# Pathway rows gathered during the first layer, by way of DRAM, and a clear of DRAM in 30 parts

### What is the reference?

```python
def _L1_cond_ref(x, pathway_ids, compartment_ids, time_steps, scale_type, ...):
    h = _ln(x, pw_g[pathway_ids], pw_b[pathway_ids])      # the pathway table
    h = _ln(h, cp_g[compartment_ids], cp_b[compartment_ids])
    t = _ln(x, tm_g[time_steps], tm_b[time_steps])
    m = x + _mlp_ln(memory_state, ...)[:, None, :]
...
    cat = jnp.concatenate([w[0]*h, w[1]*t, w[2]*m, w[3]*n, w[4]*r, w[5]*s], axis=-1)
    return _mlp_ln(cat, int_W1, int_b1, int_W2, int_b2, int_g, int_be)

x = x + _L0_ffn_ref(_L0_cond_ref(x, cond_512, ...), ...)
x = x + _L1_ffn_ref(_L1_cond_ref(x, ...), ...)            # top 2 of 8 experts
```

### What was edited?

The gathers are no longer made where the second layer needs them. One gather is issued in each of the steps 3 to 6 of each block of the first layer (`GATHER` = 3), so gather c = 4 b + k stands at g = 16 b + 3 + k. It goes into one of two staging tiles, `pw_row0` and `pw_row1`, in turn, and waits until the gather before the last has been stored from that tile. SyncE stores each tile to a new DRAM tensor `pw_rows` (128 KB), and loads the 512 KB of a block with one DMA into `pw`: block 0 at step 98, block b+1 at step `COND_AT[b]` + 3, after `pathway(b)`. The two clears become 30 parts of 9 rows for each partition, 585 KB each: eight at steps 8 to 15 of blocks 0 to 2, six in block 3. SyncE's loop therefore runs over all steps from 0 on, and the loads of x for blocks 4 to 7, `pm64`, `pm32`, `p2` and the first ids are issued in it. TensorE, VectorE and ScalarE keep their instructions and their order. The diff, with what only declares buffers and semaphores left out:

```diff
     0, 1, 2, 2, 3, 4, 4, 5, 6, 7, 8, 9, 10, 11, 12, 13, 14, 15, 15, 16, 16, 18)
 COND_AT = (102, 110, 118, 126, 136, 144, 152, 160)
 AW, MLP, TABLES, PARTS = 40, 89, 98, 129
+GATHER, CLEAR, CLEARS = 3, 8, 15
 
 TILES_AT = (150, 189)
 ADD_A, ADD_B = 14, MTILES + 4
...
+    pw_row = [at(J, 0, "pw_row0", [P, 2 * P]), at(O, 0, "pw_row1", [P, 2 * P])]
+    pw_rows = nc.dram_tensor("pw_rows", (NBATCH, P, 2 * P), F32, kind="Internal").ap()
...
             e.memset(tabT, 0.0).then_inc(*tab_zeroed.up(0, "tabT"))
             e.memset(bias_raw, 0.0).then_inc(*tab_zeroed.up(0, "bias"))
 
-        def fetch(b, half):
+        def gather(c):
             w.wait_ge(loaded["tok"], 16)
-            if b > 0:
-                w.wait_ge(*pn_pool.at(b - 1, "shifted"))
-            for j in (2 * half, 2 * half + 1):
-                c = TILES * b + j
-                e.indirect_dma_start(pw[:, j, :], None, ins["pw"], bass.IndirectOffsetOnAxis(
-                    ap=tok_ids[:, c:c + 1].bitcast(U32), axis=0)).then_inc(pw_loaded[b], 16)
+            if c >= 2:
+                w.wait_ge(pw_stored[c % 2], 16 * (c // 2))
+            e.indirect_dma_start(pw_row[c % 2], None, ins["pw"], bass.IndirectOffsetOnAxis(
+                ap=tok_ids[:, c:c + 1].bitcast(U32), axis=0)).then_inc(pw_gathered[c % 2], 16)
 
         def pathway(b):
             w.wait_ge(*norm_act.at(b, "n1z3"))
-            w.wait_ge(pw_loaded[b], 16 * TILES)
+            w.wait_ge(pw_loaded[b], 16)
             if b > 0:
                 w.wait_ge(*feat_pe.at(b - 1, "t0"))
             e.tensor_tensor(z2, z1, pw[:, :, 0:P], ALU.mult).then_inc(*pn_pool.up(b, "scaled"))
...
                 "p (t k) -> p t k", k=2)).then_inc(*rows_pool.up(b, "dest"))
 
         def sort(b, j):
-            w.wait_ge(rows_zeroed[b // GROUP], 16)
+            w.wait_ge(rows_zeroed[b // GROUP], 16 * CLEARS)
             w.wait_ge(*rows_pool.at(b, "dest"))
             w.wait_ge(*y_act.at(b, "second"))
             w.wait_ge(*pick_dve.at(b, "pos"))
...
                     if not av_on_dve(b, n):
                         av_product(b, n)
             due(g, VALS + 7, scale_values)
+            b, k = block_at(g, GATHER, TILES)
+            if b >= 0:
+                gather(TILES * b + k)
             if g == MLP:
                 tables_zeroed()
-            if g == TABLES:
-                w.wait_ge(*outs_pe.at(NBLK - 1, "outs"))
-                fetch(0, 0)
-                fetch(0, 1)
             cond_due(g, PN, pathway)
             cond_due(g, CHOOSE, rows)
             for j in range(TILES):
                 cond_due(g, SORT + j, lambda b: sort(b, j))
-            for half in range(2):
-                if g - PN - 1 - half in COND_AT[:-1]:
-                    fetch(COND_AT.index(g - PN - 1 - half) + 1, half)
             t = tile_at(g, 4)
             if t >= 0:
                 spread_results(t)
...
                 await_weight(w, c - len(stage))
             e.dma_start(stage[c % len(stage)][:, 0:width], w_src[which][:, first:first + width]).then_inc(w_loaded[c % len(stage)], 16)
 
+        def store_pathway(c):
+            w.wait_ge(pw_gathered[c % 2], 16 * (c // 2 + 1))
+            e.dma_start(pw_rows[c], pw_row[c % 2]).then_inc(pw_stored[c % 2], 16)
+
+        def load_pathway(b):
+            for k in range(2):
+                w.wait_ge(pw_stored[k], 16 * (TILES // 2) * (b + 1))
+            if b > 0:
+                w.wait_ge(*pn_pool.at(b - 1, "shifted"))
+            e.dma_start(pw, pw_rows[TILES * b:TILES * (b + 1)].rearrange("t p d -> p t d")).then_inc(pw_loaded[b], 16)
+
         def load_ids(b):
             if b > 1:
                 w.wait_ge(*feat_pe.at(b - 2, "mixed"))
             e.dma_start(ids[b % 2], ins["ids"][:, b * BLK:(b + 1) * BLK]).then_inc(ids_loaded[b % 2], 16)
 
-        def clear(group):
+        def clear(part):
+            group, k = divmod(part, CLEARS)
             w.wait_ge(*zeroed.at(0, "row"))
             n = SORTED_ROWS // P
-            e.dma_start(sorted_rows[group].rearrange("(p n) d -> p n d", n=n),
-                        zero_row.unsqueeze(1).broadcast_to([P, n, ROW])).then_inc(rows_zeroed[group], 16)
+            m = n // CLEARS
+            e.dma_start(sorted_rows[group].rearrange("(p n) d -> p n d", n=n)[:, m * k:m * (k + 1), :],
+                        zero_row.unsqueeze(1).broadcast_to([P, m, ROW])).then_inc(rows_zeroed[group], 16)
 
         def load_experts(n):
             w.wait_ge(*projected.at(NZ0 - 1, "z"))
...
         e.dma_start(tabs_raw, ins["tabs"]).then_inc(loaded["tabs"], 16)
         e.dma_start(idval, ins["c_idval"]).then_inc(loaded["idval"], 16)
         e.dma_start(tok_ids, ins["tok_ids"]).then_inc(loaded["tok"], 16)
-        for b in range(2, NBLK):
-            load_x(b)
-            if b == 3:
-                clear(0)
-            if b == 5:
-                clear(1)
-        w.wait_ge(*keys_pe.at(NBLK - 1, "keys"))
-        e.dma_start(pm64, ins["pm64"]).then_inc(loaded["pm64"], 16)
-        e.dma_start(pm32, ins["pm32"]).then_inc(loaded["pm32"], 16)
-        w.wait_ge(*outs_pe.at(NBLK - 1, "outs"))
-        e.dma_start(p2, ins["p2"]).then_inc(loaded["p2"], 16)
-        load_ids(0)
-        load_ids(1)
-        for g in range(MLP, END):
+        load_x(2)
+        load_x(3)
+        for g in range(END):
+            if g < TABLES and g % 16 == 0 and g // 16 + 4 < NBLK:
+                load_x(g // 16 + 4)
+            if g % 16 >= CLEAR and 8 * (g // 16) + g % 16 - CLEAR < 2 * CLEARS:
+                clear(8 * (g // 16) + g % 16 - CLEAR)
+            if g == MLP - 10:
+                w.wait_ge(*keys_pe.at(NBLK - 1, "keys"))
+                e.dma_start(pm64, ins["pm64"]).then_inc(loaded["pm64"], 16)
+                e.dma_start(pm32, ins["pm32"]).then_inc(loaded["pm32"], 16)
+            b, k = block_at(g, GATHER, TILES)
+            if b >= 0:
+                store_pathway(TILES * b + k)
+            if g == TABLES:
+                w.wait_ge(*outs_pe.at(NBLK - 1, "outs"))
+                load_pathway(0)
+                e.dma_start(p2, ins["p2"]).then_inc(loaded["p2"], 16)
+                load_ids(0)
+                load_ids(1)
+            if g - PN - 1 in COND_AT[:-1]:
+                load_pathway(COND_AT.index(g - PN - 1) + 1)
             if g == PARTS - 1:
                 for n in range(E1):
                     load_experts(n)
```

More of the change, by code:

```diff
@@ L356, in build @@
     ids_loaded = [semaphore(f"ids_loaded{k}") for k in range(2)]
+    pw_gathered = [semaphore(f"pw_gathered{k}") for k in range(2)]
+    pw_stored = [semaphore(f"pw_stored{k}") for k in range(2)]
     pw_loaded = [semaphore(f"pw_loaded{k}") for k in range(NBLK)]
```

### What did one profiled run look like?

How to read it: one execution, slowest core, us unless ns; L and a number is a source line. 1 busy time by engine, 2 the same in 40 slices (tenths; PEclk the granted TensorE clock), 3 DMA queues, 4 the chain that set the end, 5 groups by cost and what they waited for, 6 DMA issues and landing times.

```text
span 913.4 us, 12673 instructions
## 1 busy us (share of the span) xinstructions
PE 716.5 (78%) x3283; PEld 527.4 (58%) x3283; DVE 630.4 (69%) x1800; ACT 543.8 (60%) x1555; POOL 534.4 (59%) x489
## 2 busy tenths in 40 slices
PE   2122988999999999997999898767675875769991
PEld 1021766777777778775776776545453543546561
DVE  4788877889888898898887876746862533412432
ACT  5423443687877777775676876577663533436661
POOL 4927597784957839567653638425626445455552
PEclk9999999999999999999999999978896878979996
DMA  7799669920000000000100001511122111115425
GB/s 219 220 144 144 68 94 145 149 32 1 13 1 0 1 1 6 1 1 0 58 13 23 24 13 47 176 39 41 55 56 65 36 48 52 48 59 154 121 77 155
DMA packets 72486, 59.35 MB, mean 65 GB/s; under 512 B 5728, under 2 KB 65280, under 8 KB 72288
## 3 DMA queue, kind: packets, MB, share of 16 engines
q1 hardware_dynamic: 66336, 44.97, 27.1%
q0 software_dynamic: 6080, 13.58, 4.4%
HBM read 29.08 MB, written 29.44 MB: 64 GB/s over the span
## 4 chain that ended last, share of the span: by engine, by line
PE 47%; DVE 22%; issue 9%; POOL 8%; ACT 6%; another core or an unknown queue 5%; DMA 1%; SPq 1%; POOLq 0%; DVEq 0%; ACTq 0%
PE bank L626 6%; PE bank L627 6%; PE bank L867 5%; PE bank L633 5%; PE bank L544 5%; POOL av_l L1922 4%; PE bank L887 3%; DVE z_l L1167 2%; PE bank L615 2%; ACT terms L1731 2%; PE bank L685 2%; PE bank L687 2%; PE bank L686 2%; DVE osum_l L1048 1%
## 5 line engine op out<-in xcount | busy, mean ns | idle before, releaser
L1928 POOL TENSOR_TENSOR zl_l<-z_l,zh_l 128x512 fp32r<-128x512 f32 x128 | 166.5, 1305 | 120.0 <-ACT zh_l L1681 119.8
L1731 ACT ACTIVATE terms<-bank,w_out_l 128x128 f32<-128x128 f32 x512 | 164.5, 501 | 82.6 <-PE bank L687 66.1
L1922 POOL TENSOR_TENSOR av_l<-sc_l,kd_l 128x512 f32<-128x512 f32 x124 | 150.8, 1248 | 36.6 <-ACT sc_l L1624 31.6
L626 PE MATMUL bank<-zh_l,wqkvhi_l 128*128 128x512 f32 x384 | 154.3, 402 | 2.3 <-ACT qT_l L1690 2.3
L627 PE MATMUL bank<-zh_l,wqkvlo_l 128*128 128x512 f32 x384 | 151.9, 396 | 0.0
L1985 POOL DMA_INDIRECT planes<-res_l,dest_l x78 | 76.3, 978 | 79.5 <-ACT res_l L1848 38.4
L633 PE MATMUL bank<-zl_l,wqkvhi_l 128*128 128x512 f32 x384 | 112.8, 402 | 4.2 <-POOL zl_l L1928 4.2
L1167 DVE TENSOR_TENSOR z_l<-x0T_l,bank 128x512 f32<-128x512 f32 x128 | 87.0, 680 | 34.0 <-PE bank L615 28.6
L1485 DVE TENSOR_TENSOR hp_l<-sg_l,bank 128x256 f32<-128x256 f32 x78 | 32.6, 419 | 105.5 <-ACT sg_l L1836 72.7
L1681 ACT ACTIVATE zh_l<-z_l 128x512 fp32r<-128x512 f32 x128 | 85.7, 669 | 25.4 <-PE bank L633 20.1
L1048 DVE TENSOR_REDUCE osum_l<-av_l 128x32 f32<-128x512 f32 x128 | 82.7, 677 | 11.9 <-POOL av_l L1922 11.6
(11 more groups left out here) (289 smaller groups left out, 1545.7 us busy)
## 6 DMA issues: line engine op xcount, KB each, us to landing
sorted<-zero_row SPq DMA_DIRECT2D x2, 8775.0 KB, 65.7
xs_l<-sorted SPq DMA_DIRECT2D x78, 65.0 KB
parts_l<-planes SPq DMA_DIRECT2D x16, 256.0 KB
w_ff_l<-in_w_ff SPq DMA_DIRECT2D x8, 384.0 KB, 3.9
xT_l<-in_xT SPq DMA_DIRECT2D x8, 256.0 KB, 4.1
x<-in_x_tok SPq DMA_DIRECT2D x1, 2048.0 KB, 9.9
ids_l<-in_ids SPq DMA_DIRECT2D x8, 256.0 KB
out<-x SPq DMA_DIRECT2D x8, 256.0 KB
```

Source lines behind the costliest of these rows:

```text
L626: e.matmul(bank[i], wqkv[0][:, k, i, :], zh[n % RING], start=k == 0, stop=False)
L1731: e.activation(terms[four // 2][:, :, n % 8], ob[:, col(i)], ACT.Copy, bias=0.0, scale=w_out[b % 2][:, j, n:n + 1]).then_inc(*out_act.up(b ...
L1922: e.tensor_tensor(dst, p, v, ALU.mult).then_inc(*av_made.up(av_count(b, n)[0], "av"))
L1928: e.tensor_tensor(zl[n % RING], z[n % 3], zh[n % RING].bitcast(F32), ALU.subtract).then_inc(*z_split.up(n, "z"))
```

### How long did it take before?

| | us |
|---|---|
| median of 3 executions | 910.94 |
| lowest and highest | 910.65 and 914.58 |
| the profiled execution: span from the first to the last instruction (no other time of it is given) | 913.4 |
| TensorE busy | 716.5 (78%) |
| VectorE busy | 630.4 (69%) |
| ScalarE busy | 543.8 (60%) |
| GpSimd busy | 534.4 (59%) |

### What was predicted before the run?

TensorE was taken to bound the first layer, POOL its end, and unknown waits behind POOL's runs of indirect DMAs the stretch after. Gains of 19.3 us less 0.5 gave -18.8 off the 910.9 median: 892.1 us, range 883 to 913.

### Did it help?

The kernel now needs 1.5% less time.

The change is 1.5% faster: **897.82 us** in the median of 4 executions (895.43 to 902.23) against 910.8 for the kernel before (909.88 to 914.58). The ratio is 0.9851, with an interval of 0.9817 to 0.9885. That is 13.0 us, where 18.8 were forecast. The profiled execution took 896.36 us, with a span of 894.6.

A forecast was written before the change was run, and what follows sets the result against it.

The forecast's parts named there:

- End of the first layer, 4.7: Four gathers leave a POOL stretch without gaps (546.70 to 566.81 us); POOL still paces TensorE, so 4.7 us won.
- Run of 12, 3.6: POOL's run of 12 indirect DMAs up to 598.69 us loses 4 gathers and ends earlier: 3.6 us won, bounds 0 and 5.1.
- Two runs of 8, 2.5 each: Runs for blocks 4 and 5 become runs of 4, pieces of 3.50 and 3.69 us at stake: 2.5 us won each.
- Run of 16, 5: Block 6's run becomes a run of 12; of four unknown pieces, 13.3 us, 4.1 to 10.8 go: 5 us won.
- the count of DMAs in a run: Rule that unknown waits behind POOL's runs depend on how many indirect DMAs each holds; it prices the late gains.
- The rival that had the unknown waits not go by the count: Waits go by the sorts alone or TensorE's own queue; only 5.2 us won, 905.7 us; chance 0.15.
- Gathers in the first layer, 0: Each moved gather costs POOL 1.28 us, 5.1 of 17 us free per block; idle time absorbs it: 0 us.
- The slow rival in which VectorE and POOL shut each other out: VectorE blocked beside the new gathers, 3 us in each of 8 blocks, 24 us back: 916.1 us; chance 0.04.
- Their wait, 0: First-layer gathers wait for the store of the last but one; a round trip up to about 9 us is hidden: 0.
- Loads on SyncE, +0.5: At 443.99 us p2 queues behind a 512 KB load and lands just after VectorE asks for it: 0.5 us lost.
- The slow rival's mechanism: POOL waits for stores behind clears in SyncE's queue; at a 14 us round trip 5 us per block lost, 932; chance 0.09.
- Won and lost again: Each stall after the first layer only covers the next; 2 to 3 us of gain left, 908.5 us; chance 0.10.

The follow-up runs named there:

- e8: The kernel before without block 3's four gathers at the end of the first layer (block 3 uses block 2's rows): 909.96 us in one execution.
- e4: The changed kernel run again unedited, for a second profile: 899.51 us, ratio 0.9858 to the kernel before.
- e3: The changed kernel plus 16 gathers that nobody reads, in the old places behind pathways 3 to 6: 911.62 us, ratio 0.9994 to the kernel before.
- e9: The changed kernel with a 128 x 512 memset behind each sort DMA of blocks 1 to 7: 877.69 us, ratio 0.9616 to the kernel before.
- e12: The kernel before with 128 x 512 memsets behind sorts (blocks 1 to 7) and gathers (blocks 4 to 7): 887.66 us, ratio 0.9687.
- e11: The changed kernel with 128 x 8 memsets behind sort DMAs (blocks 1 to 7) and result DMAs up to tile 32: 899.09 us, 0.9817 to before.
- e5: The changed kernel without its 32 gathers and 32 stores, the 512 KB loads reading x instead: 898.17 us, ratio 0.9859 to the kernel before.
- e7: The changed kernel with one staging tile, each gather waiting for the store just before: 905.25 us, ratio 0.9912 to the kernel before.
- e1: The kernel before with only the clears in 30 parts and the change's SyncE loop, gathers as before: 910.9 us, ratio 0.999.
- e2: The changed kernel with each of the two clears as one whole DMA: 924.59 us, ratio 1.0134 to the kernel before.
- e6: The changed kernel with each pair of a block's sorts waiting until the pair before has landed: 896.35 us, ratio 0.9821 to the kernel before.

### Why was the prediction right and wrong?

The sign and the range held; the gain was 13.0 us where 18.8 were forecast, and the difference is nearly one term. The late terms came close, but the rule that they rest on is only half of the mechanism, so their closeness is in part luck.

- **End of the first layer, 4.7, with the 1 for block 1's gathers: mis-sized.** The step that failed is "so POOL still paces it and nearly all is won". Measured: -0.2 us at the end. The bounds, 3.5 to 5.1, did not hold it either, since they weighed only POOL against TensorE; the lock between VectorE and POOL was a rival for the new gathers only, and it struck here, between VectorE and `zl`, where gathers were taken away (e8). The 1 us for block 1 was there (the matmul at 484.97 came at 483.61, 1.4 earlier) and was lost again by 533 (0.5 ahead). Without this, the forecast's own sum is 18.8 - 5.5 = 13.3.
- **Run of 12, 3.6:** 3.7 us in the table and 3.2 by the means of three profiles. Its piece of 6.96 became 5.82, and 2.22 in e4, so the run ended earlier and a wait stayed, as the step had it.
- **Two runs of 8, 2.5 each:** 5.5 us together in the table, 4.1 by the means, against 5.0. Both pieces are gone. **Run of 16, 5:** 5.6 by the change's profile (9.4 to 15.0), 5.3 by e4's (6.9 to 12.2), 4.6 by the means. Here the four pieces, 13.3 us, shrank to less than 1, more than the step's bound of 10.8, and TensorE gained about half of that: a piece's length is not what its going wins.
- **The rule behind these three, "the count of DMAs in a run", is half of it, though it gave about the right sizes:** the count matters at 1.28 us from DMA to DMA (e3), and at a lower rate the waits of a longer run are gone (e9, e12), while an instruction between that takes no time does nothing (e11). Fewer DMAs at the same rate and as many at a lower rate both shorten the pile, so the trace of before could not tell them apart; but its tail could have raised the doubt, where results follow each other slowly. The rival that had the unknown waits not go by the count priced only the loss of this gain, not that the waits could be had by going slower.
- **Gathers in the first layer, 0:** held (e5). The slow rival in which VectorE and POOL shut each other out took its price from rows of 3.19 and 3.20 us; the second of them ends 0.03 us behind a pair of `zl` (483.10), as the held instructions above end behind theirs, so what held it was the subtraction and not the making of a gather. The two steps of 3.85 and 3.00 us set against that rival lie ahead of the 3.19 us; the step that holds it took 5.69 us (448.18 to 453.87), but so did the same step of the block before (382.01 to 387.70), so the argument stands. **Their wait, 0:** held; the round trip is 4.7 to 4.9 us, where about 6 were estimated, and one tile less makes it show (e7).
- **Loads on SyncE, +0.5:** not there. The block loads land 3.8 us after issue in the median, and `p2`, issued at 444.33 behind the first of them, landed 4.0 us later and was first used at 452.02.
- **The clears, 0:** held alone (e1), but they are the condition of the wait's 0. The slow rival's mechanism is e2's, where the clear was whole; it priced 5 us in each of 8 blocks, and there one block paid 27.
- **"Won and lost again"** has its part: e5, e6 and the two profiles of the change move by several us between 665 and 895 us, and e6's lead of 4.8 us over the change at 620 us was spent by 680.
- **What was to show the forecast right** had a sign that misled: "the last `zl` of the first layer 4 to 5 us earlier" came true on POOL (5.7) while TensorE's last matmul of that layer gained 0.2. A sign has to be read on the engine that sets the end.

### What carries over to other kernels?

A stretch paced by one engine is worth, at most, the idle time that its waiter shows in its own rows; read those (here 2.8 us) before pricing the work that leaves (5.1). Where waits grow without a name behind a dense train of GpSimd's indirect DMAs, try to spread the train before moving it: one memset behind each sort won some 20 us here, on top of the 13 of the whole change. And a new wait on a DMA can grow to the length of a transfer ahead of it in the same queue (30.44 us in e2).

### What did the runs show of the hardware that was not expected?

- In runs of 8 and more, indirect DMAs of 128 rows issued 1.28 us apart on GpSimd went with waits of 2 to 7 us on other engines that nothing in the trace explains; at 1.41 us in part, at 1.68 us hardly (unknown pieces 28, 22 and 9 us). The change's runs of 4 at 1.28 us have none. In the last tiles of the change, where they come 1.64 us apart, the chain has no unknown piece between 792 and 815 us:

```profile
801.68 0.96 POOL L1988 DMA_INDIRECT planes<-res_l,dest_l  x1 [0.68 <-issue]
803.32 0.95 POOL L1988 DMA_INDIRECT planes<-res_l,dest_l  x1 [0.68 <-issue]
```

- At the end of the first layer GpSimd's 128 x 512 subtraction held VectorE's 128 x 4 instructions for 1.7 to 1.9 us, over ten times their 0.16, and the making of an indirect DMA did not.
- After 2.53 us of idle TensorE the granted clock was 0.62 in the mean of 559 to 563 us; matmuls of 512 columns followed each other there every 0.43 us (561.11, 561.54) and later every 0.23 (564.78, 565.01), so the price of the wait was more than its length. It is not so each time: after 2.60 us in e5 the granted clock was 1.00 from 560 to 564 us.
